# A two-layer graph network on one core: sets turned later, additions that wait for their own span, and a last store issued by ScalarE

**Trace summary.** The page is one execution under the profiler, slowest core; times in us unless marked ns, Lnnn a source line. Parts: engine busy times, 40 slices in busy tenths (PEclk is TensorE's granted clock), DMA queues, the critical chain, the costliest instruction groups (busy, mean ns, idle before and its releaser), DMA issues.

```text
span 1127.5 us, 21041 instructions
## 1 busy us (share of the span) xinstructions
PE 936.0 (83%) x7410; PEld 791.6 (70%) x7847; DVE 720.4 (64%) x1521; ACT 473.3 (42%) x884; POOL 835.3 (74%) x917
## 2 busy tenths in 40 slices
PE   5677677677677887888898889899999989799796
PEld 5644455344344775675677678899999979689786
DVE  8876887667677667656566666624335455546657
ACT  1366775665765566556465555500000010001105
POOL 7877777777777777777777777777777777777715
PEclk9998986887977999796699999999999999779888
DMA  9357766665666779777788799898999988667843
GB/s 295 101 158 266 249 222 225 208 218 175 230 214 205 238 227 285 236 258 237 246 265 246 260 316 299 261 296 256 264 268 294 266 241 232 189 176 205 209 110 90
DMA packets 185723, 260.28 MB, mean 231 GB/s; under 512 B 68651, under 2 KB 163883, under 8 KB 179019
## 3 DMA queue, kind: packets, MB, share of 16 engines
q1 hardware_dynamic: 158328, 215.61, 59.2%
q0 software_dynamic: 26992, 42.82, 15.7%
q10 hardware_dynamic: 290, 0.44, 0.1%
HBM read 173.15 MB, written 85.62 MB: 230 GB/s over the span
## 4 chain that ended last, share of the span: by engine, by line
PE 43%; POOL 27%; issue 11%; DVE 8%; ACT 7%; DMA 2%; DVEq 1%; ACTq 0%
POOL gath L923 25%; PE bank_q L1639 23%; ACT counts_raw L1026 5%; PE edges_ps L1639 4%; PE seg_odd L1583 3%; PE seg L1583 3%; PE bank_q L1615 2%; PE bank_b L1615 2%; DVE hots_raw L1468 2%; DMA gath<-table_h,srcs 2%; PE bank_a L1543 1%; POOL gath L908 1%; DVE hots_raw L1466 1%; DVE msg L1370 1%; ACT edges_ps L1080 1%
## 5 line engine op out<-in xcount | busy, mean ns | idle before, releaser
L923 POOL DMA_INDIRECT gath<-table_h,srcs x806 | 786.2, 975 | 245.5 <-issue 242.4
L1639 PE MATMUL bank_q<-piece_raw,early_late 128*96 128x250 bf16 x2805 | 338.4, 273 | 7.2 <-DVE sumT L1492 4.9
L1639 PEld LDWEIGHTS bank_q<-piece_raw,early_late 128*96 128x96 bf16 x2805 | 304.4, 124 | 2.0 <-issue 0.5
L1026 ACT CAST counts_raw<-bank_q 128x490 bf16<-128x490 f32 x300 | 185.5, 618 | 200.9 <-PE bank_q L1615 197.4
L1026 ACT CAST counts_raw<-bank_b 128x490 bf16<-128x490 f32 x300 | 186.3, 621 | 48.5 <-PE bank_b L1615 47.0
L1615 PE MATMUL bank_q<-hots_raw 128*128 128x245 bf16 x626 | 134.8, 300 | 83.8 <-ACT counts_raw L1026 56.5
L1468 DVE TENSOR_TENSOR hots_raw<-counters,kb 128x1960 bf16<-128x1960 bf16 (+1 forms) x157 | 182.6, 1163 | 0.0
L1615 PE MATMUL bank_b<-hots_raw 128*128 128x245 bf16 x624 | 134.3, 300 | 20.2 <-ACT counts_raw L1026 7.1
L1583 PE MATMUL seg_odd<-onehot,msg 128*97 128x64 f32 (+1 forms) x832 | 107.6, 283 | 24.6 <-DVE msg L1370 24.2
L1583 PE MATMUL seg<-onehot,msg 128*97 128x64 f32 (+1 forms) x830 | 111.1, 290 | 20.1 <-DVE msg L1370 19.8
L1583 PEld LDWEIGHTS seg<-onehot,msg 128*97 128x97 f32 x830 | 103.0, 192 | 29.9 <-DVE msg L1370 28.1
(11 more groups left out here) (237 smaller groups left out, 796.7 us busy)
## 6 DMA issues: line engine op xcount, KB each, us to landing
counts_hbm<-counts_raw SPq DMA_DIRECT2D x50, 1531.2 KB
piece_raw<-counts_hbm SPq DMA_DIRECT2D x250, 250.0 KB
edg<-in_edge SPq DMA_DIRECT2D x166, 240.0 KB
gath<-table_h,srcs POOLq DMA_INDIRECT x806
piece_raw<-counts_hbm SPq DMA_DIRECT2D x38, 125.0 KB
piece_raw<-counts_hbm SPq DMA_DIRECT2D x25, 187.5 KB
counts_raw<-counts_hbm SPq DMA_DIRECT2D x4, 625.0 KB, 6.4
table_h<-stage SPq DMA_DIRECT2D x12, 192.0 KB, 5.7
```

The source lines that it names most:

```text
L923: pool.indirect_dma_start(gath[0:k, u % GS * UT + j, :], None, table[0], bass.IndirectOffsetOnAxis(ap=srcs[0:k, t:t + 1], axis=0)).then_in ...
L1026: act.copy(counts[:, k % 2, :, i * WD:(i + 2) * WD].rearrange("p a (w n) -> p a w n", w=2), counted).then_inc(s_kept, 1)
L1639: mm = pe.matmul(sums(r)[0:D, 0:DN], parts[:, FINE[c] + i, part, :], rows, start=(first and i == 0 and part == 0), stop=(last and i == til ...
```

**Starting point.**

| | before |
|---|---|
| median of 3 runs | 1130.23 us (1127.15 to 1131.82) |
| profiled execution | 1129.3 us |
| span in the profile | 1127.5 us |
| busy: TensorE | 936.0 us (83%) |
| busy: GpSimd | 835.3 us (74%) |
| busy: VectorE | 720.4 us (64%) |
| busy: ScalarE | 473.3 us (42%) |
| mean granted TensorE clock | 0.901 |

**Task.**

```python
# x: 6250 nodes x 96; 106250 edges (src, dst), sorted by dst; edge_attr: 106250 x 96
def layer0(x, bases, W_pre, b_pre, W1, b1, W2, b2, src, dst):
    h = gelu(x @ W_pre + b_pre)
    aggr = segment_sum(h[src] * bases, dst, num_segments=n)
    x = x + aggr
    return x + gelu(gelu(x @ W1 + b1) @ W2 + b2)

def layer1(x, edge_index, W_lin, b_lin, W_root, b_root):
    deg = segment_sum(ones, dst, num_segments=n)
    dinv = rsqrt(maximum(deg, 1.0))
    h = x @ W_lin.T + b_lin
    agg = segment_sum(h[src] * (dinv[src] * dinv[dst])[:, None], dst, num_segments=n)
    return relu(agg + x @ W_root.T + b_root)

x = layernorm(x + layer0(x, edge_attr, ...))
x = layernorm(x + layer1(x, edge_index, ...))
```

**Change tried.** Three things change. Within the last chunk's phases, sets 3 and 4 are not turned any more; they are turned in the loop over sets, directly ahead of their first counts. Set 1 is turned between the first counts of sets 0 and 1, and set 2 behind phase 12, where both sets had been turned behind phase 1. `dense` waits for the latest earlier addition to the same span, where it waited for the addition directly before it. The two transfers that store the last set are issued by ScalarE instead of SyncE.

```diff
@@ schedule
     step1(0, 0)
-    behind = {1: ((0, 1), (0, 2)), 5: ((0, 3), (0, 4), (1, 0), (1, 1)), 12: ((1, 2),)}
+    behind = {5: ((1, 0), (0, 1), (1, 1)), 12: ((0, 2), (1, 2))}
     for p in phases_of(CUTS - 1):
         order.append(("step0", p, CUTS - 1))
         order.extend(("step1",) + step for step in behind.get(p, ()))
     order += [("back", c) for c in range(FINALS - LAST_BACKS, FINALS)]
-    done = [x[2] for x in order if x[0:2] == ("step1", 1)]
+    turned, done = ([x[2] for x in order if x[0:2] == ("step1", p)] for p in (0, 1))
     for c in range(FINALS + 2):
         if c < FINALS:
-            if c >= EAGER:
+            if c not in turned:
                 step1(c, 0)
-            elif c not in done:
+            if c < EAGER and c not in done:
                 step1(c, 1)
             step1(c, 2, 3)
         if 1 <= c <= FINALS:
@@ SyncE, step_1
-                if p == 7:
+                if p == 7 and c < FINALS - 1:
                     sp.wait_ge(s_y, n + 1)
                     if by_vector(c):
                         sp.wait_ge(s_y_rest, of_its_kind(n, c) + 1)
@@ ScalarE, step_1
                     last.then_inc(s_y, 1)
+                if p == 7 and c == FINALS - 1:
+                    act.wait_ge(s_y, n + 1)
+                    act.wait_ge(s_y_rest, of_its_kind(n, c) + 1)
+                    rows = by_rows(out, c)
+                    for part in ROWS:
+                        act.dma_start(rows[part], back(c)[part]).then_inc(s_out[c % ZS], 16)
@@ VectorE, dense
-                if r > 0:
-                    dve.wait_ge(s_dense, r)
+                same = [v for v in range(r) if runs[v][0] == e]
+                if same:
+                    dve.wait_ge(s_dense, same[-1] + 1)
```

**Estimate beforehand.** The prediction took GpSimd's gathers to bound the kernel up to about 1077 us and TensorE the last 50 us. Additions 0.4, turns 0.4 and stores 1.2 summed to 2.0 us less: 1128.2 us, between 1124.5 and 1131.5.

**After the run.** The kernel needs nearly the same time, 0.43% less.

The changed kernel took 1124.18 us (median of 7 runs, 1121.34 to 1126.56), the one before 1130.23 us (7 runs beside them, 1123.59 to 1132.50). The ratio is 0.9957, with a 95% interval of 0.9937 to 0.9977: 4.9 us less, between 2.6 and 7.1. By the ratio that is 1125.4 us, where 1128.2 was forecast. The profiled executions lie nearer together, at spans of 1127.5 and 1124.8 us (1129.3 and 1126.56 us of their own time), so the traces can show only 2.7 us.

The account below looks back on a forecast made before the run.

Parts of the forecast that it names:

- What bounds the kernel: Whole kernel: GpSimd's gathers bound it to about 1077 us, untouched by the change; only the last 50 us, TensorE-limited, can move.
- Additions, 0.4 us: Additions before the last unit: dropping 0.20 us waits gives back 1.0 us, part is swallowed, 0.4 us stays.
- The run of five ahead of the messages: Before the last unit: some five additions, each 0.61 us after the other, give back 1.0 us without the wait.
- The reason given for the part that is lost: Last messages need a gather issued at 1075.3 us, so of the additions' 1.0 us only 0.4 us stays.
- Turns, 0.4 us: Last chunk: its chain shortens by about 1.5 to 2 us, set 0 is ready sooner; 0.4 us left for it.
- moved and not removed: Loop over sets: TensorE has hardly any idle time behind the turns, so sets 4 and later come almost when they did.
- the windows' clocks, 0.74 and 1.00: TensorE near the end: the stretch from 1084 to 1097 us runs at 0.74 against 1.00 after it.
- the way in which the change could lose: TensorE gets the lower clock another 13 us: adds some 3 to 4 us, giving 1132 us; chance of slower 0.04.
- Stores, 1.2 us: Kernel's end: SyncE's last issue ends 2.5 us behind the data; two issues of 0.61 us leave the tail, 1.2 us.
- The sum: Whole kernel: 0.4 + 0.4 + 1.2 = 2.0 us less, so 1128.2 us, a change of 0.2%.

**Why the forecast had the direction and missed the causes.**

The main cause first. Of the 4.9 us measured, the traces show 2.9, all behind the last unit's messages, and 2.3 of these, the largest part that a trace shows, come from TensorE's clock. Before, TensorE stood idle for 1.51 us ahead of the first set's turn, and from 1 us behind it its granted clock was 0.50, the lower of the two levels, for 6.8 us; after, it stood idle for 0.71 us and the clock stayed at 1.00. With the three last waits, the turns and the store changed and every other addition waiting as before, the kernel took 0.9975 of the time (0.996 to 0.999). The kernel before with nothing changed but eight unused products in that idle time took 0.9975 as well, at a granted clock of 1.00. The Trainium skill, page "TensorE: Matmul & The Clock Gate", section "What's actually happening", says that the chip sets the array's rate by how busy it has been of late. The traces agree as far as they go: behind 1.51 us of idle time the clock fell to 0.50, and with that time filled it stayed at 1.00.

The times do not say how much of the 4.9 us this is. With nothing but the additions' waits relaxed, all of them, the kernel took 0.9954 (0.9938 to 0.997), as little as with the whole change, though the clock fell in its one trace. With the turns moved as well it took 0.998 (0.9965 to 0.9994), though the clock stayed up in that trace. So there is a second cause, the relaxed waits ahead of the last messages: with these alone the kernel took 0.9959, about as little as with the whole change, and no trace shows how. The two gains do not add up (0.9975 and 0.9959 apart, 0.9957 together), and why is open.

Step by step:

- **What bounds the kernel.** The forecast had the gathers as the limit up to 1077 us, held that nothing in the change touches them, and took it that only the last 50 us could move. This step failed. In the trace before, the last messages that waited for a gather start at 1046.52 us. From there on the chain that ended last runs over TensorE's sums and VectorE's work, and from 1077 us to the first turn over VectorE alone, through the waits that the change takes away. The last full messages start 5.5 us behind the start of the last gather without waiting for it. After, the last gather started at 1073.9 us instead of 1075.3 and the messages at the same time, 1080.85 us. The times say as well that more than the last 50 us can move: with the additions' waits relaxed everywhere but behind those messages, and the turns and the store as before, the kernel took 0.9959 (0.9941 to 0.9977). Where along the kernel this gain arises is not found. The 31 late ones of these waits alone gave 0.9994, as TensorE's pace and then a gather take their place there, and the first 137 gave 0.9987. Of the 4.9 us, the 2.9 of the end leave 2 us with an error of about as much.
- **Additions, 0.4 us.** The time from the last full messages to the last group's addition fell by 0.58 us, from 3.23 to 2.65, in every kernel with the new waits at the end. Additions that do not wait for the one before do save time, as forecast, but not where the forecast put it, and the term was a little too small. Of the 0.58 us, 0.35 had been gained when the last of the three additions behind the messages began, and 0.23 came between it and the group's addition (0.52 us of idle time before, 0.29 after). The run of five ahead of the messages gave nothing that the traces show: TensorE delivers a run every 0.64 us there, and an addition that does not wait for the one before waits for that. The reason given for the part that is lost, a gather that the last messages need, is not in these two traces.
- **Turns, 0.4 us.** Alone they gave nothing: 0.9994 (0.998 to 1.0008), and 34.98 us from the last group's addition to GpSimd's last row against 34.73. The argument that they are moved and not removed held: the last chunk's x2 was turned 1.0 us sooner, and the loop of the sets took it back. Together with the shorter idle time they went with a clock that did not fall: 2.3 us less than before, or 2.5 us less than with the turns moved and the clock fallen. The forecast read the windows' clocks, 0.74 and 1.00, and used them only for the way in which the change could lose: TensorE granted the lower clock for longer. It did not ask what the 1.51 us of idle time ahead of the slow stretch did, and that this change shortens it.
- **Which of the two keeps the clock.** Turns alone, behind 1.51 us idle: it fell. Waits alone, behind 0.93 us: it fell. Both, behind 0.93, 0.71 and 0.70 us: it stayed, in three traces. Old order, idle time filled: it stayed. So idle time is the lever, and at 0.93 us the outcome is not settled by its length: the old order fell and the new one did not, once each. Whether the order helped there or chance did was not tried.
- **Stores, 1.2 us.** Wrong: with the store moved alone the kernel took 0.9995 (0.998 to 1.001). The forecast took the last issue, 2.5 us behind ScalarE's last rows, for the end of the chain. The end was GpSimd's closing drain of 7.2 us, which begins 1.2 us or more behind its last row (1118.81 us) and ended at 1127.2 us, while SyncE was through at 1126.4. Moving two issues only gave SyncE more slack, 2.0 us instead of 1.1.
- **The sum.** 2.0 us were forecast from 0.4, 0.4 and 1.2. The traces have 0.6 from the additions, 2.3 from the clock and none from the stores. The direction, and a change within 0.5% of the time by the ratio (0.43%), came out. By the ratio the time is 1125.4 us, inside the range of 1124.5 to 1131.5; the median itself, 1124.18 us, lies 0.3 us below it. That the sum landed this near was luck: 1.2 us for stores that gave nothing stood in for a clock and for earlier waits that had no price, and two of the three terms had the wrong size or cause.

**What to carry to other kernels.**

Where a stretch of matrix products has a granted clock below 1.00, look at the idle time just ahead of it, and price what shortens or fills it: here the lower clock behind 1.51 us of idle time cost 2.3 to 2.6 us, and eight products into a free bank gave that back. Before naming what bounds a stretch, look for the last row that really waited for it: the gathers of the kernel before went on for 29 us behind the last wait for one. Where two changes are timed together, time each alone as well: here the waits alone took as little as all three parts. Before pricing a store at the end, list the closing instructions of every engine: the last data need not be what ends last. A wait that is taken away is worth only its distance to the next one; here 0.61 us became 0.64.

**What the runs showed of the hardware.**

- GpSimd's closing drain took 7.16 to 7.24 us in all eleven traces, from 1.1 to 1.5 us behind the start of its last row on; that of the other engines took 0.15 us or less (SyncE's 7 ns).
- The clock fell 0.5 to 2.1 us after TensorE had begun again, not while it was idle, and stayed at the lower level for 6.8 us in each of the seven traces where it fell here, although TensorE was busy for 7.6 to 8.0 of the 8 us behind the first turn.
- A wait of VectorE for its own instruction before costs start-to-start time: additions of 96x250 start 0.33 us apart without it (1082.47 and 1082.80), 0.45 us apart with it at the same place before (1082.70 and 1083.15), and 0.61 us apart with it in the run ahead (1077.51 and 1078.13). Why the two with the wait differ was not tried. The Trainium skill, page "VectorE: DVE Perf Modes", section "The DRAIN you can't avoid", says of a chain of eight copies that the semaphore costs nothing extra. For the additions here the measurement decides, and the wait costs 0.12 to 0.28 us.
